# A selective-scan block on eight cores: partition-major arrays, a split convolution, and the weight W_ff finished on POOL at the end

## The chip, the cores and the metric

The kernel runs on the 8 cores of one Trainium2 chip, each with the same program on its own data; cores don't talk to each other. The time of a run is the device time of the slowest core in microseconds (us). Each core has five engines with a queue each: PE (matrix products, transposes), DVE (vector), ACT (activations), POOL (vector, cannot read the PE's accumulators) and SP (issues DMAs). Engines meet only through semaphores. PE writes into PSUM, here one tensor `banks` of 8 banks of 512 float32 per partition; everything else lives in SBUF, 128 partitions wide.

## The reference

Input x is 4 sequences of 1024 tokens with D = 256 channels. All in float32:

```
xn    = layernorm(x)
xc    = silu(causal_conv4(xn) + conv_b)                 # depthwise, 4 taps
delta = softplus(xc Wd^T + bd);  B = xc Wb^T;  C = xc Wc^T     # 16 states
h_n   = exp(-exp(log_a_n) * delta_t) * h_n + delta_t * xc_t * B_n,t  # scan over time
y     = sum_n C_n,t h_n
attn  = (y * sigmoid(xn Wg^T + bg)) Wo^T + bo
w     = int4 rounding of kernel (scale = max|kernel|/7)
ffn   = xn w + bias + (xn a) b
out   = x + attn + ffn
```

## The kernel before

A pair of cores has one sequence: each core computes 512 tokens (MAIN); the core with the second half gets the first half as PREFIX (reversed in time), from which it needs only the state at its end. The other core has zeros there and does the same work. T = 512 tokens are 4 token tiles (`tt`) of 128; 256 channels are 2 halves (`h`) of 128.

**Loads.** SP and ACT issue the loads in order (L277 to L287, L404 to L408). Every array lies in HBM in its natural row order, so that a tile pair of x or a weight matrix reaches a partition in two runs of 1 KB.

**Opening.** PE starts with 32 products of zeros (`keep_busy`, L885, called with `WARM_UPS`), then the low-rank product a b into bank 6 (L891), whose copy `ab_sb` ACT makes at once (L425, ahead of its copy of the transposed xn, L427). Then come transposes of xn (L754), the convolution of channel half 0 on PE (`convolve`, L767: four taps, 512 columns each) for PREFIX and MAIN, and the projections of delta (L782). Half 1 of the convolution is on DVE (L580, L604, L607), its last tap on ACT (L431). ACT's `silu` (L440, L443) makes xc. DVE's `quantise_residual` (L677 to L684) and `quantise_rest` (L688 to L691) turn `kernel` into the weight `Wff` = int4 weight + a b, with scales and splits from POOL (L333 to L354). After `project_bc` (L854), PE transposes u = delta * xc (`turn_u`, L813), computes B of the prefix (`project_bp`, L791), which ACT copies (L505), and starts on the states.

**The loop over 16 states n.** PE: `fill_b(n)` (L801) spreads B_n of the prefix over the partitions in bank 0; `turn_ub(n, h)` (L828, L831) turns u * B_n into a ring of three banks (1 to 3). DVE: `start_state(n, h)` (L625) sums the prefix to the initial state, `scan(n, h)` (L648) does the recurrence. PE turns the scanned states back (`turn_states`, L865), ACT multiplies them with C_n (`times_c`, L471), PE adds them up (`sum_states`, L876). ACT makes the decays (`state_exps`, L461) three states ahead, POOL multiplies the prefix part with u (`times_u`, L360) and with the diagonal of B_n (`times_b`, L372, L375). Each engine's order is fixed by its program text; `fill_b(n+1)` waits for `start_state(n)`, since both use bank 0.

**The linear part.** xn Wff needs 4 token tiles (`linear`, L846), 2 products of 256 columns each. Tiles 0 and 1 stand in the loop at n = 13 and 14 (`FIRST_LINEAR`), ahead of `turn_ub` and `fill_b`; they go to bank 0, ACT copies them out (L532) and POOL adds them to `xb` = x + biases (L400). Tiles 2 and 3 stand in the tail and stay in PSUM, where the output projection (L947) adds to them.

**The tail.** `turn_states`, `sum_states` of the last two states, DVE's gate (L734), 8 output products (L947), DVE's three additions of xb (L741) and three stores (L292).

## Time and profile before

Three runs took 113.21, 112.99 and 113.08 us, median 113.08. The profiled execution took 113.41 us; its span on the slowest core, core 0, is 111.9 us, and 1.5 us lie around it.

| engine | busy us | share of the span | instructions |
|---|---|---|---|
| PE | 103.5 | 93% | 672 |
| DVE | 88.5 | 79% | 163 |
| ACT | 79.4 | 71% | 136 |
| POOL | 77.0 | 69% | 107 |

The span cut in 40 slices of 2.8 us: busy tenths of the engines, the clock granted to PE in tenths, and the DMA engines' busy share.

```profile
PE   3999997999987999999999999999999999998970
DVE  0086677797979887899999999999999976796350
ACT  0066545149695999999999999999999992553200
POOL 3009306780809499999999999999999999920000
PEclk9999999999996569999999999999999999999999
DMA  1889400000000000000000000000000000000013
```

Read it from left to right: loads in the first 14 us, an opening to about 45 us in which no engine but PE is full, the state loop to about 98 us in which all four are, and a tail. PE's clock shows a stretch below full between 33.6 and 42 us.

### The profile page before, as it was taken

Reading aid. Unit: us, or ns where it says so; the run is one execution under the profiler, and the core shown is the slowest. Engines: PE = TensorE matmul, PEld = TensorE weight load, DVE = VectorE, ACT = ScalarE, POOL = GpSimd, SP = SyncE. Lnnn points to the kernel's source line nnn. Section 1 sums busy time; section 2 is a strip of 40 time slices with the busy share of each in tenths; the row PEclk is TensorE's granted clock in tenths of the full one; section 3 lists DMA queues with packets and bytes.
Section 4 is the critical chain, followed back from the end, with each engine's and each line's share of the span. In section 5 each row is a group of like instructions: output and inputs, shape, how many; then the busy total and the mean of one; then the engine's idle time right before and its main releaser. Section 6 shows DMA issues by size and latency. Waiting matters only on the chain.

```text
span 111.9 us, 2520 instructions; the slowest of 8 cores (109.9 to 111.9 us)
## 1 busy us (share of the span) xinstructions
PE 103.5 (93%) x672; PEld 81.1 (73%) x672; DVE 88.5 (79%) x163; ACT 79.4 (71%) x136; POOL 77.0 (69%) x107
## 2 busy tenths in 40 slices
PE   3999997999987999999999999999999999998970
PEld 1334654444586846998999989989999899978750
DVE  0086677797979887899999999999999976796350
ACT  0066545149695999999999999999999992553200
POOL 3009306780809499999999999999999999920000
PEclk9999999999996569999999999999999999999999
DMA  1889400000000000000000000000000000000013
GB/s 50 221 192 322 104 11 3 0 0 0 3 0 9 0 0 0 0 6 0 0 3 6 0 0 0 0 9 0 0 0 9 0 0 0 0 6 0 0 63 125
DMA packets 3756, 3.19 MB, mean 28 GB/s; under 512 B 912, under 2 KB 3600, under 8 KB 3744
## 3 DMA queue, kind: packets, MB, share of 16 engines
q1 hardware_dynamic: 2656, 2.23, 7.0%
q10 hardware_dynamic: 1088, 0.81, 2.7%
q8 instruction: 6, 0.10, 0.3%
q14 instruction: 6, 0.05, 0.1%
HBM read 2.51 MB, written 0.52 MB: 27 GB/s over the span
## 4 chain that ended last, share of the span: by engine, by line
PE 88%; issue 4%; ACT 2%; DVE 1%; POOL 0%; ACTq 0%; DVEq 0%; POOLq 0%
PE banks L876 13%; PE banks L865 12%; PE banks L828 11%; PE banks L885 9%; PE banks L831 8%; PE banks L801 7%; PE banks L767 6%; PE banks L782 6%; PE banks L839 4%; PE banks L947 3%; PE banks L791 2%; PE banks L846 2%; PE banks L854 2%; PE banks L813 1%; PE banks L891 1%
## 5 line engine op out<-in xcount | busy, mean ns | idle before, releaser
L360 POOL TENSOR_TENSOR exps<-exps,u 128x1024 f32<-128x1024 f32 (+1 forms) x18 | 38.7, 2154 | 3.9 <-ACT exps L461 3.9
L648 DVE TENSOR_TENSOR_SCAN hist<-exps,h,banks 128x512 f32<-128x512 f32 (+1 forms) x32 | 38.2, 1233 | 0.5 <-DVE exps L625 0.5
L461 ACT ACTIVATE exps<-steps,a_col 128x1024 f32<-128x1024 f32 x32 | 36.8, 1263 | 0.0
L471 ACT ACTIVATE hc_tok<-banks,bc_tok 128x256 f32<-128x256 f32 x64 | 27.1, 599 | 6.4 <-PE banks L865 6.4
L625 DVE SCALAR_TENSOR_TENSOR exps<-exps,prefix_counts_sb,banks 128x512 f32<-128x512 f32 x32 | 22.6, 740 | 3.8 <-PE banks L801 3.8
L876 PE MATMUL banks<-ident_sb,hc_tok 128*128 128x128 f32 x128 | 18.3, 276 | 1.0 <-ACT hc_tok L471 0.4
L865 PE MATMUL banks<-ident_sb,hist 128*128 128x128 f32 x128 | 17.0, 273 | 0.1
L828 PE MATMUL banks<-b_diag,u_tok 128*128 128x128 f32 x112 | 17.1, 275 | 0.0
L876 PEld LDWEIGHTS banks<-ident_sb,hc_tok 128*128 128x128 f32 x128 | 13.9, 141 | 3.9 <-issue 2.9
L865 PEld LDWEIGHTS banks<-ident_sb,hist 128*128 128x128 f32 x128 | 14.5, 140 | 1.1 <-issue 1.1
L828 PEld LDWEIGHTS banks<-b_diag,u_tok 128*128 128x128 f32 x112 | 14.9, 191 | 0.1
L831 PE MATMUL banks<-ident_sb,ub_tok 128*128 128x128 f32 x72 | 13.8, 289 | 0.0
L375 POOL TENSOR_SCALAR ub_tok<-u_tok,bc_tok 128x256 f32<-128x256 f32 x23 | 11.4, 508 | 0.8 <-ACT u_tok L508 0.8
L885 PE MATMUL banks<-warm 128*128 128x512 bf16 x34 | 10.2, 469 | 1.7 <-POOL warm L308 1.7
L801 PE MATMUL banks<-ident_sb,bp_tok 128*128 128x128 f32 x64 | 10.1, 283 | 0.9 <-ACT bp_tok L505 0.8
L372 POOL TENSOR_SCALAR b_diag<-ident_sb,bc_tok 128x128 f32<-128x128 f32 x28 | 10.4, 391 | 0.0
L831 PEld LDWEIGHTS banks<-ident_sb,ub_tok 128*128 128x128 f32 x72 | 9.8, 152 | 0.8 <-issue 0.8
L885 PEld LDWEIGHTS banks<-warm 128*128 128x128 bf16 x34 | 3.9, 116 | 7.2 <-issue 5.2
L801 PEld LDWEIGHTS banks<-ident_sb,bp_tok 128*128 128x128 f32 x64 | 7.6, 142 | 1.3 <-issue 1.3
L782 PE MATMUL banks<-xc,WdT 128*128 128x512 f32 x16 | 7.3, 597 | 0.7 <-ACT xc L443 0.7
L767 PE MATMUL banks<-xn,taps 128*128 128x512 f32 x16 | 7.4, 597 | 0.2 <-issue 0.2
L551 DVE BATCH_NORM_STATS2 stats<-x_tok 128x6 f32<-128x256 f32 x8 | 2.8, 411 | 5.8 <-DMA x_tok<-x 5.8
(105 smaller groups left out, 117.7 us busy)
## 6 DMA issues: line engine op xcount, KB each, us to landing
x_tok<-x SPq DMA_DIRECT2D x2, 256.0 KB, 6.0
x_tok<-x ACTq DMA_DIRECT2D x2, 256.0 KB, 6.2
kern_sb<-kern ACTq DMA_DIRECT2D x1, 256.0 KB, 8.3
WdT<-wd_t SPq DMA_DIRECT2D x1, 256.0 KB, 8.2
bias_sb<-bias SPq DMA_DIRECT2D x1, 256.0 KB, 8.0
WgT<-wg_t SPq DMA_DIRECT2D x1, 256.0 KB, 7.9
WoT<-wo_t SPq DMA_DIRECT2D x1, 256.0 KB, 8.2
out<-xn_tok SPq DMA_DIRECT2D x1, 256.0 KB, 2.9
```

Source lines behind the costliest of these rows:

```text
L360: nc.gpsimd.tensor_tensor(eu, eu, u[:, PREFIX, halves], ALU.mult).then_inc(eu_ready, halves.stop - halves.start)
L461: nc.scalar.activation(exps[:, n % EXPS, h].rearrange("p c t -> p (c t)"), steps[:, h].rearrange("p c t -> p (c t)"), ACT.Exp, scale=a_col ...
L471: ins = nc.scalar.activation(hc_tok[:, n % 2, tt], hT_ps[:, tt], ACT.Identity, scale=bc_tok[:, tt, STATE + n:STATE + n + 1])
L625: nc.vector.scalar_tensor_tensor(out=eu, in0=eu, scalar=prefix_counts[:], in1=b_ps, op0=ALU.mult, op1=ALU.mult, accum_out=h0[:, n, h:h + 1 ...
L648: nc.vector.tensor_tensor_scan(hist_slot(n)[:, h, tok], decays(n, h)[:, tok], ub_ps(i)[:, tok], start, ALU.mult, ALU.add).then_inc(scanned, 1)
L767: ins = nc.tensor.matmul(conv_ps(c), taps[:, k], conv_tokens(c, h, k), start=(k == 0), stop=(k == TAPS - 1))
L801: ins = nc.tensor.transpose(b_ps[:, tt * P:(tt + 1) * P], bp_tok[:, tt, n:n + 1].broadcast_to([P, P]), ident[:])
L828: nc.tensor.matmul(ub_ps(i)[:, tt * P:(tt + 1) * P], u_tok[:, tt, h * P:(h + 1) * P], b_diag[:, n % TOKS, tt], start=True, stop=True)
L831: ins = nc.tensor.transpose(ub_ps(i)[:, tt * P:(tt + 1) * P], ub_tok_slot(n)[:, tt, h * P:(h + 1) * P], ident[:])
L865: ins = nc.tensor.transpose(hT_ps[:, tt, h * P:(h + 1) * P], hist_slot(n)[:, h, tt * P:(tt + 1) * P], ident[:])
L876: ins = nc.tensor.matmul(y_ps(j)[:, h, t * P:(t + 1) * P], hc_tok[:, n % 2, 2 * j + t, h * P:(h + 1) * P], ident[:], is_transpose=True, st ...
L885: nc.tensor.matmul(banks[:, bank], warm[:, 0:P], warm[:], start=True, stop=True)
```

## The change

It has seven parts, made together.

1. The host lays x, the weights and the output out by partitions, so that the views in the kernel lose their `rearrange` and a load has one run of 2 KB per partition.
2. `WARM_UPS` goes from 32 to 27.
3. MAIN's channel half 0: PE convolves only the first 256 tokens. The other 256 go to `late_acc`: last tap on ACT, three taps on DVE after `convolve_main`.
4. ACT copies `ab_sb` after it has normalised MAIN, not ahead of the transposed xn.
5. PE does `project_bp` ahead of `turn_u`; DVE, not ACT, copies `bp_tok`. ACT copies u tiles 0 and 1 first, without waiting for DVE; DVE then reads these two tiles from SBUF.
6. The end of the quantisation (three DVE instructions) becomes four POOL instructions behind its last `times_u`.
7. `linear` leaves the loop: no copy by ACT, no addition by POOL. All four tiles are computed in the tail and stay in PSUM (banks 3, 3, 0, 1).

```diff
-    WARM_UPS = 32
+    WARM_UPS = 27
+    LATE = T // 2
-    x_in = dram("x", [2, T, D])
+    x_in = dram("x", [2, P, TT, D])
-    kern_in = dram("kern", [D, D])
+    kern_in = dram("kern", [P, HALVES, D])
...
-    out = dram("out", [T, D], "ExternalOutput")
+    out = dram("out", [P, TT, D], "ExternalOutput")
-        out_tile = lambda tt: banks[:, (0, 0, 3, 1)[tt], (tt == 1) * D:((tt == 1) + 1) * D]
+        out_tile = lambda tt: banks[:, (3, 3, 0, 1)[tt], (tt == 1) * D:((tt == 1) + 1) * D]
 # POOL, behind times_u(STATE - 1)
+            pool.wait_ge(residual_ready, 1)
+            link(nc.gpsimd.tensor_scalar(q_val[:], q_val[:], -QMAX - 1.0, QMAX, ALU.max, ALU.min))
+            link(nc.gpsimd.tensor_scalar(q_val[:], q_val[:], 1.0, ROUND, ALU.mult, ALU.add))
+            link(nc.gpsimd.tensor_scalar(q_val[:], q_val[:], -ROUND, s_q, ALU.add, ALU.mult))
+            pool.wait_ge(ab_copied, 1)
+            nc.gpsimd.tensor_tensor(Wff[:].rearrange("p h d -> p (h d)"), q_val[:], ab_sb[:],
+                                    ALU.add).then_inc(wff_ready, 1)
             pool.wait_ge(rest_loaded, 16 * 2)
...
-            for tt in range(COPIED):
-                pool.wait_ge(linear_copied, tt + 1)
-                pool.wait_ge(xb_link, 1)
-                nc.gpsimd.tensor_tensor(xb[:, tt], xb[:, tt], linear_sb[:, tt], ALU.add).then_inc(xb_ready, 1)
 # ACT
             normalise(PREFIX, range(TT - 1, TT))
-            act.wait_ge(ab_done, 1)
-            nc.scalar.copy(ab_sb[:], ab_ps).then_inc(ab_copied, 1)
...
             last_taps(PREFIX)
             normalise(MAIN, range(TT // 2))
+            act.wait_ge(ab_done, 1)
+            nc.scalar.copy(ab_sb[:], ab_ps).then_inc(ab_copied, 1)
...
+                if c == MAIN and h == 0:
+                    act.wait_ge(conv_done, 2)
+                    nc.scalar.activation(xc[:, c, 0, 0:T - LATE], conv_ps(c)[:, 0:T - LATE], ACT.Silu,
+                                         bias=col(CONV_B, 0))
+                    act.wait_ge(late_done, 1)
+                    nc.scalar.activation(xc[:, c, 0, T - LATE:T], late_acc[:], ACT.Silu).then_inc(xc_ready, 1)
...
             last_taps(MAIN)
+            act.wait_ge(xt_ready[1], 1)
+            nc.scalar.activation(late_acc[:], xT_ps(MAIN, 0)[:, T - LATE:T], ACT.Identity, bias=col(CONV_B, 0),
+                                 scale=col(TAP + PAD, 0)).then_inc(late_last_tap, 1)
...
-            act.wait_ge(bp_done, 1)
-            nc.scalar.copy(bp_tok[:], bp_tok_ps).then_inc(bp_ready, 1)
-            for j in reversed(range(PAIRS)):
-                act.wait_ge(ub_first, 2 * (PAIRS - j))
-                nc.scalar.copy(u_tok[:, 2 * j:2 * j + 2].rearrange("p t d -> p (t d)"), u_tok_ps(j)
-                               ).then_inc(u_tok_ready, 1)
+            act.wait_ge(u_turned, 2)
+            nc.scalar.copy(u_tok[:, 0:2].rearrange("p t d -> p (t d)"), u_tok_ps(0)).then_inc(u_tok_ready, 1)
+            act.wait_ge(ub_first, 2)
+            nc.scalar.copy(u_tok[:, 2:4].rearrange("p t d -> p (t d)"), u_tok_ps(1)).then_inc(u_tok_ready, 1)
 # DVE
+            dve.wait_ge(late_last_tap, 1)
+            for k in range(PAD):
+                s = PAD - k
+                ins = nc.vector.scalar_tensor_tensor(out=late_acc[:], in0=xT_ps(MAIN, 0)[:, T - LATE - s:T - s],
+                                                     scalar=col(TAP + k, 0), in1=late_acc[:],
+                                                     op0=ALU.mult, op1=ALU.add)
...
+            dve.wait_ge(bp_done, 1)
+            nc.vector.tensor_copy(bp_tok[:], bp_tok_ps).then_inc(bp_ready, 1)
             times_b_first()
-            quantise_rest()
...
 # PE
-                    ins = nc.tensor.matmul(conv_ps(c), taps[:, k], conv_tokens(c, h, k),
+                    ins = nc.tensor.matmul(conv_ps(c)[:, 0:width], taps[:, k], conv_tokens(c, h, k)[:, 0:width],
...
             project_bc()
+            project_bp()
             turn_u()
-            project_bp()
...
             for n in range(STATE - 1):
-                if FIRST_LINEAR <= n:
-                    pe.wait_ge(h0_ready, HALVES * (n + 1))
-                    linear(n - FIRST_LINEAR, linear_ps)
-                    turn_ub(n + 1, 1)
-                    fill_b(n + 1)
-                else:
-                    fill_b(n + 1)
-                    turn_ub(n + 1, 1)
+                fill_b(n + 1)
+                turn_ub(n + 1, 1)
...
             pe.wait_ge(scanned, HALVES * (STATE - 1))
-            linear(2, out_tile(2))
+            linear(0)
+            linear(1)
             turn_states(STATE - 1, 0)
             sum_states(STATE - 2, 0)
             sum_states(STATE - 2, 1)
+            turn_states(STATE - 1, 1)
+            pe.wait_ge(h0_ready, HALVES * STATE)
+            linear(2)
             sum_states(STATE - 1, 0)
-            turn_states(STATE - 1, 1)
-            linear(3, out_tile(3))
+            linear(3)
             pe.wait_ge(wo_loaded, 16)
             sum_states(STATE - 1, 1)
```

## Rows read from the trace of the kernel before

**Rows 1.** Spans of the cores and their mean granted clock.

```profile
core 0: 111.9 us, clock 0.969
...
core 3: 110.2 us, clock 1.000
```

**Rows 2.** The chain of waits, core 0: start us, length us, what.

```profile
1.73 9.64 PE banks L885 x32
...
13.45 0.43 PE banks L885 x2
...
21.45 3.43 PE banks L767 x8
...
93.22 0.87 PE banks L876 x8
...
95.63 0.87 PE banks L846 x4
...
105.03 3.47 PE banks L947 x16
```

**Rows 3.** The same chain on core 2.

```profile
10.15 1.06 PE banks L891 x4
...
18.28 1.96 PE banks L782 x4
...
30.83 1.06 PE banks L813 x8
31.90 1.71 PE banks L791 x16
```

**Rows 4.** Timeline, ACT, core 0: start, length, engine, line, operation, count, idle before.

```profile
12.52 0.59 ACT L425 COPY ab_sb<-banks 128x512 f32<-128x512 f32 x1 [2.28 <-PE banks L891]
...
24.98 0.69 ACT L440 ACTIVATE xc<-banks,cols_sb 128x512 f32<-128x512 f32 x1 [0.44 <-PE banks L767]
...
32.24 2.17 ACT L461 ACTIVATE exps<-steps,a_col 128x1024 f32<-128x1024 f32 x2
...
35.69 1.08 ACT L508 COPY u_tok<-banks 128x512 f32<-128x512 f32 x2
...
45.26 1.57 ACT L471 ACTIVATE hc_tok<-banks,bc_tok 128x256 f32<-128x256 f32 x4 [0.21 <-PE banks L865]
```

**Rows 5.** Timeline, DVE and POOL, core 0, end of the loop.

```profile
93.39 0.75 DVE L625 SCALAR_TENSOR_TENSOR exps<-exps,prefix_counts_sb,banks 128x512 f32<-128x512 f32 x1 [1.81 <-PE banks L801]
93.66 0.76 POOL L393 TENSOR_TENSOR bias_sb<-bias_sb 128x256 f32<-128x256 f32 x1
...
97.90 0.75 DVE L625 SCALAR_TENSOR_TENSOR exps<-exps,prefix_counts_sb,banks 128x512 f32<-128x512 f32 x1 [0.72 <-PE banks L801]
```

**Rows 6.** Timeline, ACT, core 3.

```profile
43.88 1.54 ACT L471 ACTIVATE hc_tok<-banks,bc_tok 128x256 f32<-128x256 f32 x4
```

**Rows 7.** Timeline, DVE, core 3.

```profile
96.45 0.75 DVE L625 SCALAR_TENSOR_TENSOR exps<-exps,prefix_counts_sb,banks 128x512 f32<-128x512 f32 x1 [0.72 <-PE banks L801]
```

**Rows 8.** Timeline, DVE, core 0, opening.

```profile
22.61 0.74 DVE L607 SCALAR_TENSOR_TENSOR conv_acc<-banks,cols_sb,conv_acc 128x511 f32<-128x511 f32 x1
...
24.11 1.58 DVE L679 SCALAR_TENSOR_TENSOR q_res<-q_hi,sc,q_res 128x512 f32<-128x512 f32 x1
...
30.18 1.51 DVE L704 TENSOR_TENSOR u<-steps,xc 128x512 f32<-128x512 f32 x2
```

**Rows 9.** Timeline, POOL, core 0, opening.

```profile
21.01 0.69 POOL L347 TENSOR_SCALAR q_hi<-kern_sb,sc 128x512 f32<-128x512 f32 x1 [0.18 <-POOL sc L344]
21.86 0.62 POOL L350 TENSOR_SCALAR q_hi<-q_hi 128x512 f32<-128x512 f32 x1 [0.16 <-POOL q_hi L347]
...
42.65 2.38 POOL L360 TENSOR_TENSOR exps<-exps,u 128x1024 f32<-128x1024 f32 x1
```

**Rows 10.** Stretches of core 0: busy us by engine, granted clock, DMA share, GB/s.

```profile
3.00:4.00 1.00, 1.00 (x4) 0.41 (x3) 0.00 (x0) 0.00 (x0) 0.00 (x0) 1.00 1.08 331
36.00:39.00 3.00, 3.00 (x13) 2.87 (x14) 2.58 (x5) 2.85 (x6) 1.41 (x3) 0.50 0.01 3
```

More of the change, by code:

```diff
@@ L233, in build_program @@
         quant_link = sem("quant_link")
+        residual_ready = sem("residual_ready")
         wff_ready = sem("wff_ready")
@@ L268, in build_program @@
         s0, s_lo, s_res, s_all, s_q, s_inv, ns_hi, ns_lo, s_neg = (sc[:, i:i + 1] for i in range(9))
-        x_tiles = [x_in[c].rearrange("(t p) d -> p t d", p=P) for c in (PREFIX, MAIN)]
+        x_tiles = [x_in[c] for c in (PREFIX, MAIN)]
         block = ctx.enter_context(nc.Block())
@@ L291, in _ @@
                 sp.wait_ge(out_ready, n + 1)
-                sp.dma_start(out_tiles[:, first_tile:first_tile + tiles], y_out[:, first_tile:first_tile + tiles]
+                sp.dma_start(out[:, first_tile:first_tile + tiles], y_out[:, first_tile:first_tile + tiles]
                              ).then_inc(out_stored, 16)
@@ L683, in quantise_residual @@
                                                              op0=ALU.mult, op1=ALU.add))
-                quant_link_to(nc.vector.scalar_tensor_tensor(out=q_val[:], in0=q_res[:], scalar=s_inv, in1=q_val[:],
-                                                             op0=ALU.mult, op1=ALU.add))
-            def quantise_rest():
-                quant_link_to(nc.vector.tensor_scalar(q_val[:], q_val[:], ROUND, -ROUND, ALU.add, ALU.add))
-                quant_link_to(nc.vector.tensor_scalar(q_val[:], q_val[:], -QMAX - 1.0, QMAX, ALU.max, ALU.min))
-                dve.wait_ge(ab_copied, 1)
-                nc.vector.scalar_tensor_tensor(out=Wff[:].rearrange("p h d -> p (h d)"), in0=q_val[:], scalar=s_q,
-                                               in1=ab_sb[:], op0=ALU.mult, op1=ALU.add).then_inc(wff_ready, 1)
+                nc.vector.scalar_tensor_tensor(out=q_val[:], in0=q_res[:], scalar=s_inv, in1=q_val[:],
+                                               op0=ALU.mult, op1=ALU.add).then_inc(residual_ready, 1)
             def prefix_steps(h):
@@ L841, in project_gate, with linear @@
                 ins.then_inc(gate_done, 1)
-            def linear(tt, into):
+            def linear(tt):
                 pe.wait_ge(wff_ready, 1)
                 for h in range(HALVES):
-                    ins = nc.tensor.matmul(into, own_tokens(MAIN, h)[:, tt * P:(tt + 1) * P], Wff[:, h],
-                                           start=(h == 0), stop=(h == HALVES - 1 and tt < COPIED))
-                if tt < COPIED:
-                    ins.then_inc(linear_done, 1)
+                    nc.tensor.matmul(out_tile(tt), own_tokens(MAIN, h)[:, tt * P:(tt + 1) * P], Wff[:, h],
+                                     start=(h == 0 and tt != 1), stop=False)
             def project_bc():
@@ L947, in project_out @@
                     ins = nc.tensor.matmul(out_tile(tt), yg[:, h, tt * P:(tt + 1) * P], WoT[:, h],
-                                           start=(h == 0 and tt == 0), stop=(h == HALVES - 1 and tt != 0))
+                                           start=False, stop=(h == HALVES - 1 and tt != 0))
                 if tt > 0:
@@ L990 @@
     r = run_bass_kernel_spmd(nc, per_core, core_ids=list(range(CORES)))
-    halves = [r.results[core]["out"] for core in range(CORES)]
+    halves = [r.results[core]["out"].transpose(1, 0, 2).reshape(T, D) for core in range(CORES)]
     return np.concatenate(halves, axis=0).reshape(batches, L, D)
```

81 lines of the change are left out of this document (40 added, 41 removed).

## The prediction

> **What bounds the kernel now.** The first view to read is that of the spans of the cores [rows 1]: core 0 is the slowest with 111.9 us, core 3 has 110.2 us, at a mean clock of 0.969 against 1.000. The metric is the slowest core, so the sum is made on core 0, with the others as a test of what a shift in the opening is worth.
>
> Second, the chain of waits of core 0. It is PE for 88% of the span, and nearly without a gap; so the reader must ask, stretch by stretch, whether PE works or another engine has it wait. It opens with 32 products of zeros that take 9.64 us, although two of them at full rate take 0.43 [rows 2]. On core 2 the same warm-ups were over at 10.15 us, 1.22 before core 0's 11.37 (1.73 + 9.64), and its first delta projection started at 18.28 [rows 3], where core 0's starts at 19.50. So an earlier end of the warm-ups goes through the whole early opening undiminished.
>
> Third, the timelines of ACT and DVE. In the loop the balance is delicate. ACT's first `times_c` starts at 45.26 [rows 4] and the DVE's last `start_state` at 97.90 [rows 5]: 52.64 between them. On core 3 it is 43.88 [rows 6] to 96.45 [rows 7], 52.57. The DVE's start of the loop differs more between the two cores, but the end of the loop follows ACT. I take this as the loop's law: its end is the first `times_c` plus 52.6, as long as PE's text is that of before.
>
> **The change, part by part, on core 0.**
>
> Fewer warm-ups: 5 x 0.215 = 1.08 us [rows 2], so they end at 10.29 and the low-rank product at 11.35 (its 1.06 [rows 3]). The transposes need 1.02, the two filler products 0.43: 12.80. Before, the convolution began at 14.05, as ACT had copied `ab_sb` at 12.52 ahead of xn [rows 4]; with this copy (0.59) out of the way xn is there before 12.8. The convolution starts at 12.83, 1.22 earlier, the first delta projection at 18.28, where core 2 had it, and ends at 20.2. The moved copy lies in ACT's idle time ahead of the first silu.
>
> The split convolution: PE's four taps in 3.43 us [rows 2] become 1.72. But xc of MAIN now waits for DVE. A tap over 511 tokens takes 0.74 [rows 8]; one over 256 costs between 0.37 and 0.74, I take 0.5, nearer the half. With two links of 0.1 three make 1.6 to 1.7. `convolve_main` ended at 23.35, now at 22.1 to 22.2, so the late half is done at 23.7; a short silu (half of 0.69 plus start, 0.45) gives xc at 24.2. Before, the silu ended at 25.67 [rows 4]. PE, which comes to this point at 23.7, idles for 0.7 and starts the MAIN projections at 24.4 in place of 26.6: 2.2 gained, of which this part gave 1.0. If each tap costs the whole 0.74, the loss is 0.8.
>
> B of the prefix ahead of `turn_u`: projections 24.4 to 27.8, `project_bc` to 29.5, `project_bp` 1.71 [rows 3] to 31.2, `turn_u` 1.06 [rows 3] to 32.3. The other condition of `turn_u` is u on DVE: 30.18 + 1.51 = 31.69 before [rows 8]. DVE comes to the residual 0.4 later (23.7, not 23.3), but its second step, which took 1.58 instead of 0.74 beside a POOL subtraction [rows 8], now runs after that subtraction, and the wait for delta of 0.5 is gone. u is ready at about 30.6, ahead of PE. ACT's first exponentials started at 32.24 [rows 4], now at 30.0 (2.2 earlier, like delta), and are done at 32.2. So ACT copies u at 32.4, not at 35.69 [rows 4]. From this copy to the first `times_c` ACT ran 9.57 us, 0.21 of it a wait for PE. That gives 41.7 now and 45.26 before: 3.6 earlier.
>
> PE's own side of this stretch: `fill_b(0)` at 32.3, DVE's four products in two parts until 33.9, `turn_ub(0)` from 34.0, two gates of 1.7 and the transposes; the first state is turned at about 40.5. So it is there when ACT wants it. DVE loses `quantise_rest` (3.0 us, which stood ahead of its first `start_state`), and is early by over 4 us.
>
> Here one rule bears. The row: that step of 1.58 with two SBUF inputs beside a POOL instruction, where a tap with one PSUM input took 0.74 [rows 8]. The Trainium skill ("SBUF — State Buffer", section "Who interferes with whom") says that DVE and POOL share a port pair, that copies and `tensor_scalar` between SBUF operands can take it in their two-port modes, and that the second to come waits for the whole instruction of the first; this case's trace agrees for the pair of SBUF inputs. By it, DVE's products of u tiles 0 and 1, which now read SBUF, wait for POOL's `times_u(0)`, and `turn_ub(0)` starts near 35.4, not 34.0. By either figure ACT's 41.7 holds, and the sum moves by 0.3 at most.
>
> No linear part in the loop: DVE sat idle for 1.81 ahead of state 14 and for 0.72 ahead of state 15 [rows 5], each time for `fill_b`, which stood behind `linear` (0.87 [rows 2]) and `turn_ub`. Both go, 2.5 us, as DVE has work without a gap ahead of them. The last `start_state` comes at 97.90 - 3.6 - 2.5 = 91.8.
>
> The tail grows. PE must now turn the last states and do four linear tiles: 3.47 (4 x 0.87 [rows 2]); two groups of `turn_states` and four of `sum_states`, 0.44 each (two of them take 0.87 [rows 2]), 2.6; and the output, 3.47 [rows 2]. That is 9.6 us from the start of `linear(0)`. Free for it PE is about 1.8 after the last `start_state`, 93.6. But Wff comes from POOL: its last `times_u` ended about 93.66 [rows 5]; it is earlier by 3.3 (its state 2 started at 42.65 [rows 9] and now near 39.35, bound by ACT's exponentials), 90.4. Three instructions of 512 columns at a pitch of 0.85 (21.01 to 21.86 [rows 9]) and an addition at half of 2.38 [rows 9] make 3.75: Wff at 94.2. Bounds: 3 x 0.72 + 1.0 = 3.2 if nothing waits, 3 x 1.5 + 1.66 = 6.2 if each is held up like POOL's subtraction. I take the low middle, since DVE in this stretch runs on one SBUF input each. `linear(0)` at 94.3, PE's end at 103.9. Before it was 108.50 (105.03 + 3.47 [rows 2]), and 3.4 follow it. xb is ready at 98, needed at 102.
>
> The layout: with runs of 1 KB the loads already moved 331 GB/s [rows 10]. On the slowest core the normalised PREFIX was ready at 10.5 and PE now wants it at 11.35. So 2 KB runs gain nothing there, and a load later by up to 0.8 costs nothing; on both sides I put 0, with 0.3 as the end of either. The stores keep their sizes.
>
> **Sum.** Span 103.9 + 3.4 = 107.3, that is 4.6 less than 111.9. The profiled execution took 113.41, 0.33 over the median of the runs; taken off the median, 113.08 - 4.6 gives 108.5 us.
>
> **The rivals.**
>
> POOL's end is late (chance 0.12). For it: POOL was busy for nearly all of the loop, and its new chain is serial. Against: it has no idle wait in it. At the upper bound of 6.2 Wff comes at 96.6 and everything after moves by 2.4: 110.9; the middle of this case is 109.8.
>
> The clock (0.13). On core 0 it was granted at 0.50, that is 1.2 GHz in place of 2.4, from about 34.4 to 40.2 [rows 10], after a stretch of narrow products and idle time; core 3 had none of it. The new opening has as many narrow products and an idle time of about 1.3 at 32.7. Half clock over 5.8 us then puts off 2.9 us of PE's work; the first state is turned near 42.5, ACT starts 0.8 to 1.2 later, and some of this is hidden by the wait for Wff: 109.5.
>
> DVE becomes the bound of the opening (0.08): the late taps at 0.74 and slowed once, the residual slowed as before. u is then ready at 33 in place of 30.6, `turn_u` 1.8 later: 110.3.
>
> Port waits as in the rule above, on DVE's products (0.05): 108.8.
>
> The other side (0.05): the half clock returns inside the loop. In it PE works 3.55 of each 3.71 us, so that a state at half clock costs 3.4 us more. From the second such state on (6.8 over 4.6) the kernel is slower than before; with two it takes 115.3. For it: the clock did fall once on core 0. Against: no core shows it below full once the loop runs, and the loop gets denser.
>
> The change does nothing (0.02): a part of the opening that I have not seen holds the loop's start, and the tail eats the 2.5 of the loop; 113.1.
>
> **The numbers.** The forecast has 0.55, with its own range of 107.7 to 109.4 (POOL's end 0.5 to either side, the opening 0.5). The rivals at 109.5 to 110.9 bring the range to 107.4 to 110.6; what it leaves out is the slower case, the null case, the worst of POOL's, and a larger gain, some 0.17. No difference means within 0.2%, 0.23 us, about what a measurement of this kernel can tell: 0.02. Slower 0.05, faster 0.93.
>
> **What would show it.** The chain has the low-rank product at 10.3 and the first delta projection at 18.3; an idle PE of 0.7 ahead of the MAIN projections that DVE releases. ACT's copy of u starts near 32.4 and its first `times_c` near 41.7. DVE's last `start_state` is 50.1 after that. PE then waits for POOL's Wff, by under a microsecond, near 94.2. The forecast is wrong if the first `times_c` is later than 43, if the last `start_state` follows it by 52 or more, or if PE idles for 2 us ahead of `linear(0)`.

## The result and the profile after

The changed kernel takes 112.82 us, median of 20 runs (111.74 to 113.17), against 113.17 (112.69 to 113.59) for the kernel before: ratio 0.9952, 95% interval 0.9931 to 0.9973. That is a gain of 0.35 us. Forecast were 4.6 us and a time of 108.5.

The spans of the cores, from the profiled execution (112.86 us), tell at once where to look:

```profile
core 0: 108.5 us, clock 0.997
core 1: 111.2 us, clock 0.954
...
core 3: 107.7 us, clock 1.000
```

Core 0 has 108.5 us where it had 111.9 [rows 1], and seven of eight cores lie between 107.7 and 108.7. Core 1 has 111.2, and its mean granted clock is 0.954. The metric is that core. In the page (slices of 2.8 us) it shows as a low clock from the 12th to the 15th slice, and the chain of waits, nearly all PE before, is now shared with POOL:

```profile
PE   3999997979997999999999999999999999949990
...
POOL 3045416753745699969999999999999999896000
PEclk9999999999965559999999999999999999999999
...
POOL 41%; PE 39%; issue 6%; ACT 6%; DVE 5%; POOLq 0%; DVEq 0%; ACTq 0%
```

Two stretches of core 1, and the same of core 0 (columns as in [rows 10]: the third number from the end is the granted clock):

```profile
30.00:31.00 1.00, 1.00 (x12) 1.00 (x11) 1.00 (x4) 0.99 (x3) 0.00 (x0) 1.00 0.00 0
31.00:32.00 1.00, 1.00 (x9) 1.00 (x8) 0.16 (x2) 1.00 (x2) 0.00 (x0) 0.69 0.00 0
32.00:41.00 9.00, 8.31 (x28) 5.77 (x28) 5.59 (x11) 7.43 (x10) 6.79 (x9) 0.50 0.00 0
41.00:42.00 1.00, 1.00 (x8) 1.00 (x7) 0.00 (x0) 0.73 (x3) 1.00 (x2) 0.69 0.00 0
```

```profile
32.00:41.00 9.00, 7.06 (x42) 4.83 (x41) 8.25 (x15) 8.74 (x13) 8.10 (x10) 1.00 0.00 0
```

On core 1 the clock was granted at 0.50 from about 31.4 to 41.6 us, 10.3 us in all. On the slowest core of before (core 0) it was 6.8 us, about 34.3 to 41.1, and these cost far less, as shown below:

```profile
34.00:35.00 1.00, 1.00 (x8) 1.00 (x7) 1.00 (x3) 0.42 (x1) 1.00 (x2) 0.64 0.00 0
...
41.00:42.00 1.00, 1.00 (x7) 0.62 (x6) 0.77 (x1) 1.00 (x2) 1.00 (x3) 0.95 0.00 0
```

I call such a stretch at half clock (1.2 GHz) a fall.

Each run lists the clock and span of every core, so the falls can be counted. In some executions, whatever the kernel, several cores show a mean clock of 0.84 to 0.92 and the time is some per cent longer; these are left out of the counts, mean spans and ratios. The table has the executions of cores by mean granted clock (full is 0.99 or more); for each class the number of cores and their mean span. The 46 runs of the kernel before are those made beside the experiments. The time at half clock is twice the missing share times the span: 0.984 is about 3.5 us of it, 0.969 is 6.9, 0.954 is 10.2.

| kernel | runs | full | 0.984 | 0.969 | 0.954 |
|---|---|---|---|---|---|
| before | 46 | 69: 110.05 | 97: 109.66 | 202: 111.35 | none |
| changed | 20 | 93: 108.22 | 29: 109.76 | 10: 109.21 | 28: 111.14 |

In every one of these runs at least one core of eight has a fall, and the time is that core's: before, the slowest core had 0.969 in all 46 runs; in 16 of 20 runs of the changed kernel it had 0.954, in the four fastest of them (111.74 to 112.02) 0.984. A core without a fall gained 1.8 us, the slowest one 0.55 (medians 111.7 and 111.15).

The classes differ by more than the fall. PE's warm-ups end at another time on each core, and with them the first delta projection. Here it is on a core with and one without a fall, before (cores 0 and 3) and changed (cores 1 and 0):

```profile
19.50 1.95 PE L782 MATMUL banks<-xc,WdT 128*128 128x512 f32 x4 [0.68 <-ACT xc L443]
18.80 1.96 PE L782 MATMUL banks<-xc,WdT 128*128 128x512 f32 x4 [0.68 <-ACT xc L443]
```

```profile
18.68 1.95 PE L794 MATMUL banks<-xc,WdT 128*128 128x512 f32 x4 [0.68 <-ACT xc L448]
18.09 1.96 PE L794 MATMUL banks<-xc,WdT 128*128 128x512 f32 x4 [0.68 <-ACT xc L448]
```

In the profile of before the four cores whose warm-ups ended last (19.36 to 19.57) are the four at 0.969; the others lie at 18.28 to 18.80. In the changed kernel's profile core 1 is the latest of eight. So I also count from each core's own first delta projection. To its first `times_c` a core takes 25.1 us without and 25.8 with the fall before, and 23.6 and 26.3 after the change; to the end of its span 91.5 and 92.3 before, 90.3 and 92.5 after. By itself the fall costs about 0.75 before and 2.3 after the change; the rest of the 1.3 and 2.9 between the classes matches the later warm-ups (the cores with such a fall start 0.7 later in both profiles).

Now the timelines, against the rows of before. First the opening of core 0, which had no fall there (mean clock 0.997); ACT answers to [rows 4], DVE to [rows 8], POOL to [rows 9]:

```profile
23.62 0.42 ACT L442 ACTIVATE xc<-late_acc 128x256 f32<-128x256 f32 x1
...
32.45 0.59 ACT L513 COPY u_tok<-banks 128x512 f32<-128x512 f32 x1
...
41.75 1.55 ACT L476 ACTIVATE hc_tok<-banks,bc_tok 128x256 f32<-128x256 f32 x4
```

```profile
21.88 1.65 DVE L676 SCALAR_TENSOR_TENSOR late_acc<-banks,cols_sb,late_acc 128x256 f32<-128x256 f32 x3
...
33.14 1.45 DVE L640 TENSOR_SCALAR ub_tok<-u_tok,bc_tok 128x256 f32<-128x256 f32 x2 [0.23 <-ACT u_tok L513]
```

```profile
31.44 2.50 POOL L357 TENSOR_TENSOR exps<-exps,u 128x512 f32<-128x512 f32 x2 [2.26 <-ACT exps L466]
```

xc is there at 24.04, u is copied at 32.45, the first `times_c` (L476) starts at 41.75. Then the same on core 1, with its fall:

```profile
24.19 0.42 ACT L442 ACTIVATE xc<-late_acc 128x256 f32<-128x256 f32 x1
...
34.33 0.58 ACT L513 COPY u_tok<-banks 128x512 f32<-128x512 f32 x1 [1.42 <-PE banks L823]
...
45.00 1.57 ACT L476 ACTIVATE hc_tok<-banks,bc_tok 128x256 f32<-128x256 f32 x4 [0.95 <-PE banks L873]
```

```profile
35.02 0.61 DVE L640 TENSOR_SCALAR ub_tok<-u_tok,bc_tok 128x256 f32<-128x256 f32 x2 [0.65 <-ACT u_tok L513]
...
42.49 0.75 DVE L628 SCALAR_TENSOR_TENSOR exps<-exps,prefix_counts_sb,banks 128x512 f32<-128x512 f32 x1 [2.06 <-PE banks L811]
```

Up to xc core 1 is 0.6 later, since its warm-ups ended later; then `turn_u` at half clock costs 1.4 of waiting (ACT's idle time ahead of the copy), and the first `times_c` waits 0.95 more for PE: 45.00, that is 3.25 behind core 0. Last, the end of the loop and the tail of core 0, answering to [rows 5]:

```profile
90.67 1.96 POOL L390 TENSOR_SCALAR q_val<-q_val 128x512 f32<-128x512 f32 x1
...
91.75 0.72 DVE L628 SCALAR_TENSOR_TENSOR exps<-exps,prefix_counts_sb,banks 128x512 f32<-128x512 f32 x1
...
92.79 0.62 POOL L391 TENSOR_SCALAR q_val<-q_val 128x512 f32<-128x512 f32 x1 [0.16 <-POOL q_val L390]
...
94.50 1.26 POOL L394 TENSOR_TENSOR Wff<-q_val,ab_sb 128x512 f32<-128x512 f32 x1 [0.21 <-POOL q_val L392]
...
95.91 1.97 PE L856 MATMUL banks<-Wff,xn 128*128 128x256 f32 x8 [2.10 <-POOL Wff L394]
...
102.07 3.62 PE L952 MATMUL banks<-WoT,yg 128*128 128x256 f32 x16
```

POOL's first instruction of the moved quantisation (L390, the clip) takes 1.96 us where I had 0.85, Wff comes at 95.76, and `linear(0)` (L856) starts after an idle time of 2.10 that POOL ends. On core 1 each of these is 2.8 to 3.25 later (its last `start_state` is at 95.00, `linear(0)` at 98.71).

### The profile page after: what moved, and what is told of

It reads as the page before. It is cut to its first block, busy times and chain, and to the rows that moved or that the text cites. A ratio compares the mean times of both kernels' runs of the same rounds, so it can differ in the third digit from the quotient of the medians.

```text
span 111.2 us, 2509 instructions; the slowest of 8 cores (107.7 to 111.2 us)
## 1 busy us (share of the span) xinstructions
PE 102.2 (92%) x667; PEld 81.9 (74%) x667; DVE 86.0 (77%) x164; ACT 79.0 (71%) x135; POOL 79.7 (72%) x109
## 4 chain that ended last, share of the span: by engine, by line
POOL 41%; PE 39%; issue 6%; ACT 6%; DVE 5%; POOLq 0%; DVEq 0%; ACTq 0%
POOL exps L357 26%; PE banks L893 8%; POOL b_diag L369 7%; PE banks L849 5%; POOL ub_tok L372 4%; PE banks L856 3%; PE banks L779 3%; PE banks L794 3%; PE banks L952 3%; PE banks L841 3%; PE banks L803 2%; ACT exps L466 2%; DVE conv_acc L610 2%; POOL q_val L390 2%; PE banks L823 2%
## 5 line engine op out<-in xcount | busy, mean ns | idle before, releaser
L476 ACT ACTIVATE hc_tok<-banks,bc_tok 128x256 f32<-128x256 f32 x64 | 27.1, 600 | 7.6 <-PE banks L873 7.6
L372 POOL TENSOR_SCALAR ub_tok<-u_tok,bc_tok 128x256 f32<-128x256 f32 x23 | 10.8, 481 | 1.1 <-ACT u_tok L515 1.1
L893 PE MATMUL banks<-warm 128*128 128x512 bf16 x29 | 9.4, 495 | 1.7 <-POOL warm L305 1.7
L893 PEld LDWEIGHTS banks<-warm 128*128 128x128 bf16 x29 | 3.4, 120 | 6.8 <-issue 5.5
L794 PEld LDWEIGHTS banks<-xc,WdT 128*128 128x128 f32 x16 | 2.9, 189 | 4.9 <-issue 4.9
```

Source lines behind the costliest of these rows:

```text
L476: ins = nc.scalar.activation(hc_tok[:, n % 2, tt], hT_ps[:, tt], ACT.Identity, scale=bc_tok[:, tt, STATE + n:STATE + n + 1])
L893: nc.tensor.matmul(banks[:, bank], warm[:, 0:P], warm[:], start=True, stop=True)
```

## The experiments

Fourteen kernels, in the order in which they ran. "Time" is the median of a kernel's runs, the ratio is to the kernel before on the same chip. For e6, e13 and e14 no ratio is given; there the clocks and spans of the cores are compared. Mean spans are by clock class as in the table above.

My first theory: the gain is there on every core, and the falls of the clock keep it from the slowest one. The rival: POOL's late Wff keeps it on all cores, and the clock matters little.

**e1: fillers where PE is idle.**

```
             project_delta(PREFIX, 1)
+            keep_busy(4, 3)
             project_delta(MAIN, 0)
...
             fill_b(0)
+            keep_busy(3, 8)
             turn_ub(0, 0)
```

> The changed kernel with 11 products of zeros put where its PE sits idle in the opening: 3 ahead of the MAIN delta projections (idle 0.8 us), 8 ahead of turn_ub(0,0) (idle 1.9 us). Clock theory: the time is that of whichever core has its clock fall between about 31 and 41 us; a core without the fall has a span of 108.2. Idle time is part of what makes it fall, so the fillers make falls rarer or shorter: cores at a clock of 0.954 (28 of 160 before) become fewer, and the time goes from 112.8 to 110 - 111.5. Rival (POOL theory: the slow clip instruction of POOL holds the end on every core, the clock matters little): the time stays at 112.8 and no core's span changes by more than 0.2.

Measured: 112.28, ratio 0.9892 (0.9831 to 0.9953). In 48 executions of a core not one had 0.954; 8 had 0.969, at 110.61, and 33 were full at 108.17, as before the edit. The one run whose cores had 0.984 at worst took 110.80. The fillers make the falls shorter and cost a full core nothing; the ratio's interval still overlaps that of the changed kernel (0.9931 to 0.9973), the count of the falls is the clear result. The time lies above the 110 to 111.5 of the clock theory, since one core of eight with 0.969 is enough for 112.2.

**e2: fillers in the narrow projections too.**

```
             project_bc()
+            pe.wait_ge(prefix_delta_ready, 2)
+            keep_busy(0, 2)
             project_bp()
+            keep_busy(0, 2)
             turn_u()
```

> As the kernel with fillers in the idle places, and two more products of zeros behind each of the two groups of narrow projections (project_bc, project_bp), which cost 0.86 us at full clock on PE's path to turn_u. Clock theory: if the narrow products matter for the fall and idle time alone does not, the falls go only here; spans without a fall are 109.0, the time then 110.7. If falls stay as in the changed kernel, the time is 113.6. POOL theory: 113.6 in any case.

Measured: 111.64, ratio 0.9867 (0.9831 to 0.9903); 34 cores full at 109.18, 6 at 0.984 with 109.92. Each core is 1.0 slower than the changed kernel's full cores, and the kernel is 1.2 us faster. This is work added to every core that pays on the slowest. The rival, 113.6 in any case, is out. The cores at 0.984 set the time in four of the five runs, and in the profiled one (core 0) the fall is not in the opening: PE waits 2.10 for Wff, and the clock is at half from about 96.8 to 100.2, in the tail.

**e3: the clip on DVE.**

```
-                nc.vector.scalar_tensor_tensor(out=q_val[:], ...).then_inc(residual_ready, 1)
+                quant_link_to(nc.vector.scalar_tensor_tensor(out=q_val[:], ...))
+                nc.vector.tensor_scalar(q_val[:], q_val[:], -QMAX - 1.0, QMAX, ALU.max, ALU.min
+                                        ).then_inc(residual_ready, 1)
...
-            link(nc.gpsimd.tensor_scalar(q_val[:], q_val[:], -QMAX - 1.0, QMAX, ALU.max, ALU.min))
```

> The changed kernel with the clip of the weights (POOL's first of four instructions behind its last times_u, 1.96 us in the trace) moved to DVE, as the last step of the residual in the opening (0.72 us). Wff is then ready 2.0 us earlier, and linear(0) is no longer held by POOL but by PE, 0.1 to 0.4 us later than that. POOL theory: every core gains 1.6 to 2.0, time 111.0. Clock theory: the same gain on each core, since the tail is the same at either clock, but the time still follows the cores with the fall: 111.0 to 111.3, with the gap between cores of clock 0.954 and 1.0 still at 2.9. What tells them apart is that gap. If the DVE step delays u, 0.3 of the gain is lost.

Measured: 112.61, ratio 0.9921 (0.9877 to 0.9965). Full cores have 106.79, 1.43 less than 108.22; those at 0.954 have 109.96, 1.2 less than 111.14, and the gap between the two is 3.2, not gone. So POOL's clip costs 1.2 to 1.4 by either class, and the gap between the classes stays. (By the profile, from each core's own start, three cores pay about 4 for the fall here and one 2.1, so its price is not the same on every core.) But the time went down by only 0.2 from the 112.82 of the changed kernel, and the two ratios' intervals overlap: the runs spread from 111.14 to 113.10. The 0.954 cores number 41 of 88 here, 28 of 160 in the changed kernel, and lie between 109.0 and 111.5, so that the slowest of several sets the time; why there are more of them is not shown. Part of the clip's gain is also lost in the opening, as core 0 shows on DVE and on POOL:

```profile
26.29 0.75 DVE L700 SCALAR_TENSOR_TENSOR q_val<-q_res,sc,q_val 128x512 f32<-128x512 f32 x1
27.14 1.30 DVE L702 TENSOR_SCALAR q_val<-q_val 128x512 f32<-128x512 f32 x1
28.37 2.31 DVE L708 TENSOR_TENSOR_SCAN steps<-prefix_delta,banks 128x511 f32<-128x511 f32 x2
30.61 0.66 DVE L715 TENSOR_TENSOR u<-steps,xc 128x512 f32<-128x512 f32 x1
```

```profile
26.49 3.09 POOL L378 TENSOR_TENSOR u<-prefix_delta,xc 128x512 f32<-128x512 f32 x2 [2.90 <-ACT prefix_delta L452]
```

The clip (L702) takes 1.30 us, beside POOL's `times_u` (26.49 to 29.58), where the instruction ahead of it took 0.75 and I had expected 0.72. It did so on all eight cores, and the same clip took 1.30 in the kernel before as well (L689, beside `times_u`). u's product comes later by it, ACT's copy of u starts at 33.39 in place of 32.45, and the first `times_c` at 42.69 in place of 41.75. Of these 0.9, 0.2 are later warm-ups (first delta projection 18.32 against 18.09), and 0.7 of the gain is given back before the loop begins. At the end POOL's three instructions without the clip (the last one is shown) let `linear(0)` start at 94.64 with no wait for POOL, in place of 95.91:

```profile
93.21 1.28 POOL L393 TENSOR_TENSOR Wff<-q_val,ab_sb 128x512 f32<-128x512 f32 x1 [0.21 <-POOL q_val L391]
```

**e4: fillers in the kernel before.**

```
             project_bc()
+            pe.wait_ge(prefix_delta_ready, 2)
+            keep_busy(0, 2)
             turn_u()
             project_bp()
+            keep_busy(3, 4)
...
+                    if n == 0:
+                        keep_busy(7, 5)
                     fill_b(n + 1)
```

> The kernel before with 11 products of zeros in its opening: 2 behind project_bc, 4 behind project_bp, 5 ahead of fill_b(1), places where its PE waits for 0.3, 0.8 and about 1 us on a core at full clock. Clock theory: in the kernel before a fall costs 1.6 of the span of the slowest core (111.8 against 110.2), less than the 2.9 of the changed kernel; without falls the time goes from 113.2 to about 111.9. The difference between the two kernels without falls is then 1.7 to 2.0, not the 0.35 that was measured. POOL theory: no change, 113.2.

Measured: 112.42, ratio 0.9936 (0.9910 to 0.9963). All 72 cores are at full clock, mean 110.23. So 11 products of zeros alone bring the kernel before to as good a time as the whole change (the ratios' intervals overlap). The gain is 0.7, not the forecast 1.3, as the slowest of eight full cores still has 110.9. Against e2, in which the changed kernel is nearly without falls, the difference is 0.8 in time and 1.05 on a full core; I had said 1.7 to 2.0, without e2's fillers' own 0.95.

So the clock theory holds: the falls, and not POOL alone, kept the gain from the slowest core. The next question was which part brings the longer fall. Theory A: the split convolution (part 3). Theory B: the order of the projections and the wait ahead of `turn_ub` (part 5).

**e5: the convolution of MAIN whole on PE.** The edit takes out `late_acc` with its ACT and DVE instructions, and the second half of the silu:

```
-                width = T if c == PREFIX else T - LATE
+                width = T
```

> The changed kernel with the convolution of MAIN's half 0 whole on PE again (no late_acc on ACT and DVE), all else kept. PE then works through the 0.8 us in which it waited ahead of the MAIN projections, and they start about 0.9 later (25.5 in place of 24.6). At full clock a core is 0.7 to 0.9 slower than 108.2. Theory A (the idle time ahead of the MAIN projections and the thinner PE work make the fall start early, at 31.4): cores of mean clock 0.954 vanish, the falls have 0.969 or less as in the kernel before, and the slowest core is at 110.9 or below: 112.5 or less. Theory B (the long fall is due to the wait of 1.9 ahead of turn_ub and the narrow projections in a row): 0.954 stays, 113.3 to 113.7.

Measured: 112.05, ratio 0.9888 (0.9857 to 0.9918). No core has 0.954. 30 are full at 109.47, and 13 have 0.969 at 109.45, the same span. That equality is luck of the start: in the profile the one core at 0.969 is the one whose warm-ups ended first (first delta projection 17.24 against 17.57 to 18.54), and counted from there its fall costs 0.8. The slowest core of three of the six runs is another, at 0.985 with 110.3 to 111.3. Its fall lies in the tail, as on core 4 of the profile:

```profile
97.00:98.00 1.00, 1.00 (x5) 0.78 (x4) 0.00 (x0) 0.00 (x0) 1.00 (x1) 0.71 0.00 0
98.00:100.00 2.00, 2.00 (x10) 1.78 (x9) 0.00 (x0) 0.40 (x2) 1.21 (x1) 0.50 0.00 0
100.00:101.00 1.00, 1.00 (x7) 1.00 (x6) 0.00 (x0) 0.44 (x2) 0.00 (x0) 0.59 0.00 0
```

PE had waited there 1.92 for Wff, `linear(0)` started at 96.14, and the span ended 14.3 later; on core 0, without a fall, 12.6 later (97.13 to 109.7). So a second place for a fall is the wait for POOL at the end, and it costs 1.7.

A full core lost 1.25, more than I said, and the kernel gained 0.8. Part 3 is a gain on each core by itself and a loss on the metric. Theory A is borne out in this: the long falls need the split convolution.

**e6: `turn_u` ahead of `project_bp` again.**

```
             project_bc()
-            project_bp()
             turn_u()
+            project_bp()
```

and the copies of `bp_tok` and u as in the kernel before.

> The changed kernel with turn_u ahead of project_bp again, bp_tok copied by ACT and u copied as in the kernel before; all else kept. At full clock a core should lose the 1.7 of project_bp on ACT's path, less what u is late: 109.5 in place of 108.2. Theory B (two groups of narrow projections in a row, then 1.9 of waiting, make the fall 10.3 us long): the falls are back at 0.969 and cost 1.3 as before, the time is 112.4 to 112.7, no slower than the changed kernel. Theory A: 0.954 stays and the time goes to 113.5 or more.

Measured: one run, 114.15. Its two cores at 0.954 have 112.2 and 112.4, no core in it is full, the others lie between 109.3 and 111.1. With one run the time is a rough one. But 0.954 stays: over all eight executions 16 cores had it, at 112.1 to 112.4, and none was full. Theory B's 112.4 to 112.7 did not come.

**e7: the layout alone, on the kernel before.** All views of HBM arrays as in the changed kernel, nothing else:

```
-    x_in = dram("x", [2, T, D])
+    x_in = dram("x", [2, P, TT, D])
...
```

> The kernel before with the new layout of the arrays in HBM alone (part 1 of the change). Every theory: x lands up to 0.8 us earlier, and as the warm-ups hold PE until 10.2 to 11.4, no core gets faster by more than 0.2; 113.0 to 113.2. If the layout has a gain of its own, 112.5 or less.

Measured: 113.15, ratio 0.9993 (0.9960 to 1.0025); full cores at 109.91, those at 0.969 at 111.25. The part that the change was named for does nothing that can be measured.

**e8: e2 and e3 together.**

> The changed kernel with the clip on DVE and all 15 products of zeros in the opening. The clip alone gave 1.4 on cores at full clock (108.24 to 106.83), the fillers alone cost 0.9 there (109.18) and took away the falls. If both add up, cores are at 107.8, the slowest at 108.6, the time 110.2, the fastest of all. If the clip's 0.8 us on DVE, which makes u late, adds PE idle time and brings falls back, a core at 0.954 has 110 and the time is 111.7.

Measured: two runs, 111.28 and 111.85, ratio 0.9859 (0.9807 to 0.9911). 12 cores are full at 107.01, better than the 107.8 forecast, but three have 0.969 and 110, one 0.984 and 110.2. Falls are back, as the second branch of the expectation had it.

**e9: whole convolution and the clip on DVE** (e5 and e3).

> The changed kernel with the convolution whole on PE and the clip on DVE. The whole convolution alone left cores at full clock at 109.5 and its falls (0.969) cost nothing there; the clip alone gave 1.4 on a core at full clock. If both add up: cores at 108.1, the slowest at 109.0, the time 110.4 to 110.8, the best so far. If the tail is no longer held by POOL, since all is later by 1.3 and PE is then the bound, the clip gives only 0.7 to 1.0: 111.0 to 111.3.

Measured: 109.42 (109.35 to 109.50), ratio 0.9661 (0.9642 to 0.9680). 28 cores are full at 107.23, 12 at 0.967 with 107.58. Spans, profiled execution:

```profile
core 0: 107.7 us, clock 1.000
...
core 2: 107.5 us, clock 0.966
...
core 4: 107.9 us, clock 0.967
```

Against e5 that is 2.2 on a full core and 2.6 in time, where the same clip gave 1.4 and 0.2 in e3. DVE's and PE's timelines of core 0 tell why, and PE's of e5 beside them:

```profile
26.67 0.43 DVE L682 TENSOR_SCALAR q_val<-q_val 128x512 f32<-128x512 f32 x1
27.03 2.33 DVE L688 TENSOR_TENSOR_SCAN steps<-prefix_delta,banks 128x511 f32<-128x511 f32 x2
```

```profile
94.21 1.04 PE L854 MATMUL banks<-ident_sb,hist 128*128 128x128 f32 x8
95.09 1.97 PE L837 MATMUL banks<-Wff,xn 128*128 128x256 f32 x8
```

```profile
94.14 1.04 PE L853 MATMUL banks<-ident_sb,hist 128*128 128x128 f32 x8
97.13 1.97 PE L836 MATMUL banks<-Wff,xn 128*128 128x256 f32 x8 [1.95 <-POOL Wff L394]
```

The clip (L682) now lies ahead of POOL's `times_u`, which starts at 27.00, and takes 0.43. The first `times_c` is where it was in e5 (43.17 against 43.12), so nothing is given back in the opening, and `linear(0)` starts at 95.09 without a wait where e5 had it at 97.13 after 1.95 for POOL: 2.04 of the 2.2. With that wait the falls in the tail are gone as well: no core of 40 has 0.984, where e5 had five of 48, at 110.2 to 111.3. The cores with a fall are 0.35 behind the full ones (107.58 against 107.23). In the profile they are the four whose warm-ups ended first; counted from their first delta projection the fall costs 1.0 there.

**e10: e9 with 8 fillers ahead of `turn_ub(0, 0)`**, as in e1.

> As the kernel with the whole convolution and the clip on DVE, and 8 products of zeros in the wait ahead of turn_ub(0,0). Clock theory: the fillers cost nothing at full clock and make falls rarer; as falls of 0.969 cost little here, the gain is 0 to 0.4. If a fall happens none the less, each filler takes 0.43 in place of 0.215 and the core is later by up to 1.7.

Measured: 109.27, ratio 0.9657 (0.9631 to 0.9683). The falls are down to 0.984 (14 of 40 cores, 107.21). It is the fastest kernel here, though one of its five runs took 109.95, and its interval does not part it from e9.

**e11: parts 6 and 7 undone** in the changed kernel: two linear tiles back in the loop, the quantisation back on DVE.

> The changed kernel with its parts 6 and 7 undone: the end of the quantisation on DVE behind times_b_first, two linear tiles in the loop with ACT's copies and POOL's additions. From the traces: the last start_state then comes 52.6 in place of 50.0 after the first times_c, and from there to PE's end it takes 10.6 in place of 13.7. So on a core at full clock parts 6 and 7 have cost 0.5, and undoing them gives 107.7 in place of 108.2. Against this, the 3 us of DVE ahead of its first start_state come back: if they reach PE's first turned state, the first times_c is later by up to 1.0 and the core is at 108.7. My forecast, which had the tail 1.2 shorter, says 109.4. The cores at 0.954 stay in any case (the split convolution is kept), near 111.

Measured: 112.46, ratio 0.9927 (0.9909 to 0.9944). Full cores have 108.48, 0.26 more than with parts 6 and 7; cores at 0.954 have 110.83, 0.3 less. So these parts gained nothing on the slowest core and next to nothing on a full one: what the loop gave (2.5 us by the sum) went into the tail. With the clip off POOL (e3) they are worth 1.7 on a full core.

**e12: parts 2 and 4 alone**, on the kernel before.

```
-    WARM_UPS = 32
+    WARM_UPS = 27
...
-            act.wait_ge(ab_done, 1)
-            nc.scalar.copy(ab_sb[:], ab_ps).then_inc(ab_copied, 1)
...
             normalise(MAIN, range(TT // 2))
+            act.wait_ge(ab_done, 1)
+            nc.scalar.copy(ab_sb[:], ab_ps).then_inc(ab_copied, 1)
```

> The kernel before with 27 warm-ups and the copy of ab_sb moved (parts 2 and 4 of the change) alone. The sum had 1.22 for this on the core whose warm-ups end last: cores at full clock go from 109.9 to 109.0 or better, the time from 113.2 to 112.0. Against it: falls in the opening become longer than 6.9 us when PE starts it earlier, and the time stays above 112.7.

Measured: 111.94, ratio 0.9891 (0.9867 to 0.9915). That is 1.3 gained, and it alone beats the whole change by 0.9 (the intervals lie apart). That it is so near the sum's 1.22 is in part luck. In the profiles the latest first delta projection moved from 19.57 to 18.70, by 0.87, and the mean of eight cores from 19.06 to 18.26; the two full cores seen have 109.5, only 0.6 less than before, where I had expected 109.0. The rest is the falls: they are at 0.969 and 0.984, on nearly every core, but in the profile 0.969 is on three of the four cores whose warm-ups ended first (17.72, 17.99, 18.27) and no longer on the latest.

Open was what in the split convolution brings the long fall: PE's new wait of 0.8 ahead of the MAIN projections, or the wait of 1.9 ahead of `turn_ub`. Each was filled alone, with the changed kernel otherwise as it is.

**e13: 3 fillers ahead of the MAIN projections.**

> The changed kernel with 3 products of zeros in the wait of 0.8 us ahead of the MAIN projections alone. If the idle time of PE there is what brings the long fall (10.3 us, clock 0.954, from 31.4 on), the cores at 0.954 vanish, as they did with all 11 fillers, and the time is 112.2 or less. If it is the thinner real work (half the convolution) or the later wait, 0.954 stays and the time is 112.8.

Measured: 112.87 over seven runs; 12 of 56 cores have 0.954 and 111.16. Nothing changed: this wait alone is not the cause. (Its one run without a fall took 110.94.)

**e14: 8 fillers ahead of `turn_ub(0, 0)`.**

> The changed kernel with 8 products of zeros in the wait of 1.9 us ahead of turn_ub(0,0) alone. If this wait keeps the fall going for its last third, the falls get shorter (0.969 or 0.984 in place of 0.954) and the time is 112.2 or less. If the fall is set by what comes ahead of 31 us, 0.954 stays; the fillers at half clock then add up to 1.7 us and the time is 113 or more.

Measured: 112.41 over seven runs; no core of 56 has 0.954, nine have 0.969 at 110.71. So without the idle PE of the late wait the last third of the fall does not come. The long fall takes both: the split convolution (e5 takes it away without a filler) and the idle PE ahead of `turn_ub`.

## Why the prediction was wrong, step by step

**Fewer warm-ups, the copy moved.** Right in the mechanism, too large in size: 1.22 forecast, 0.8 on the mean core and 0.87 on the latest by the profile of e12; the 1.3 that e12 gained in time (113.26 to 111.94, ratio 0.9891) holds cheaper falls too. The delta projections started at 18.09 on core 0 and 18.68 on core 1 (forecast 18.28). That this start differs by up to 1.3 between the cores of one run was in the rows (18.28 and 19.50) and not carried over: the slowest core is also a late one.

**The split convolution.** The three late taps took 1.65 together (forecast 1.6 to 1.7), xc came at 24.04 (24.2), and PE idled for 0.8 (0.7). Its worth on a full core was 1.25 by e5, against the 1.0 that I gave. What it does to the clock was not in the step.

**B of the prefix first, ACT's path.** u copied at 32.45 (32.4), the first `times_c` at 41.75 (41.7). DVE's products of the tiles in SBUF took 1.45 beside POOL's `times_u(0)` on core 0 and 0.61 on core 1, where POOL was through; `turn_ub(0)` started at 34.73 against 34.0. The Trainium skill ("SBUF — State Buffer", "Who interferes with whom") says that of the two engines the second to come waits. This pair of rows agrees, at 0.8 us in place of the 1.4 that I had worked out. The wait did not reach ACT's path on a full core.

**The loop.** The last `start_state` followed the first `times_c` by 50.0 us on core 0 (91.75) and on core 1 (95.00); forecast 50.1 and 91.8.

**The tail.** Here a term was mis-sized: POOL's four instructions took 5.1 us (90.67 to 95.76) in place of 3.75, and the whole error is in the clip, a max and a min, at 1.96 against 0.62 to 0.70 for the multiplications and additions of the same shape that I had priced it by. It took 1.96 on each of the eight cores, so I take it as the clip's own price and not as a wait. That made `linear(0)` 1.6 later than forecast (95.91 against 94.3); PE's work behind it took 9.8 us in place of 9.6, and what follows PE's end 2.8 in place of 3.4. Core 0 came out at 108.5, forecast 107.3. By e3 the clip is worth 1.2 to 1.4. Its wait also lets PE idle for 2.1 us ahead of `linear(0)`, and by e2 and e5 a core can then fall to half clock in the tail, for another 1.7. In the changed kernel 23 of the 29 cores at 0.984 have 109.7 to 110.4, 1.5 or more above a full one, and one of them is the slowest core in each of the four fastest runs. That these are falls in the tail is likely but not shown, as its profile has none.

**The clock.** This is the step that made the prediction wrong: its sum takes the slowest core at full clock throughout. I summed on a core that had a fall before and let it have none after, and gave the fall a chance of 0.13, as if it were a matter of one core in one run. Eight cores ran the program, the time is the slowest, and a fall hits at least one of them in every run. Its price was wrong as well: I took 5.8 us of half clock and a cost of 1.0 (109.5 against 108.5). (In the trace the fall of before lasted 6.8 us; rows 10 show only 36 to 39 of it.) Measured were 10.2 us and 2.9 (111.14 against 108.22), of them 2.3 by the fall itself. Before, 6.9 us of it had cost 1.3 (111.35 against 110.05), 0.75 by itself. The difference is mostly the length. At half clock PE loses half of the stretch, 3.4 us before and 5.1 after the change. Of this 0.7 and 2.7 reached the first `times_c`, so 2.7 and 2.4 were hidden in waits that a core at full clock has in any case: before, 0.77 for bp and 1.17 for DVE (core 3), in the changed kernel 1.94 for DVE (core 0). The change moved the start of the fall from 34.3 to 31.4 and its end hardly, and the waits hide no more than before. A core whose fall is only 3.5 us pays nothing at this point (e12: 25.1 us from its first delta projection to `times_c`, as at full clock before). Of the 4.6 forecast 1.2 went to the clip and 2.9 to the slowest core's fall with its later warm-ups; the 0.35 that was measured is close to what remains.

The rival on POOL (0.12) was right that POOL's end is late, and on a full core right in size, by luck: its middle was 1.3 above the forecast (109.8 against 108.5), and core 0 came out 1.2 above it (108.5 against a span of 107.3). But it had each instruction held up a little, where one had three times its price and the others none. The rival on the clock was the right one, too cheap and far too unlikely. Of the other side (half clock inside the loop) no trace shows a case; the second fall came behind the loop. That the layout does nothing was right (e7).

What stays open: what in the split convolution makes the fall start at 31.4, and what picks the core. When the warm-ups end has to do with it: in the profiles the falls of 0.969 are on the four latest cores before and in e7, the falls of e9 on the four earliest, and this was only read off, not varied. PE's work ahead of it is thinner by 1.7 us and filling its wait of 0.8 alone changed nothing (e13); that the work itself is, was not tried by itself. And e6's time rests on one run.

## What to carry to other kernels

Where the time is that of the slowest of eight cores, make the sum for the worst clock that any core shows, before and after alike, and count how many core executions show it: a gain on seven cores is no gain. Compare cores from the same event of their own, here the first delta projection, or a late or early start passes for the price of the fall. A step that thins PE's work ahead of a stretch of narrow products can lengthen the half clock; here it went from 6.8 to 10.3 us, and its price from 0.75 to 2.3, as PE's waits hide only the first part of it. A wait of 2 us for another engine can be followed by a fall, as in the tail of e2 and e5; without the wait, in e9, none was seen there. A few products of zeros in the remaining waits cost a full core nothing in e1 and tell quickly. Take the parts of a change one by one: here two of seven (fewer warm-ups, the moved copy) gave 1.3 us, and the whole gave 0.35; all parts but the split convolution, with the clip on DVE, gave 3.8.

## What the runs showed of the hardware

A max-min `tensor_scalar` of 128 x 512 float32 on POOL took 1.96 us, on all eight cores of the changed kernel; a multiply-add of the same shape took 0.62 to 0.70. On DVE the same clip took 0.43 in e9, where on core 0 POOL's product began only 0.1 us before its end, and 1.30 in e3, beside a product on POOL. The mean granted clock of a core lay near one of four values, 1.000, 0.984, 0.969, 0.954, and which core has which changes from run to run: over the 20 runs each of the eight cores was the slowest at least once. On core 1 of the changed kernel PE fell to half clock at 31.4, within narrow products (16 columns, behind others of 32); its longest wait since 17 us had been 0.8 us, ahead of 24.86. In the tail it fell 0.9 (e2) and 1.3 us (e5) after the end of a wait of 2.1 and 1.9 us. The 27 warm-up products that started at 1.73 took from 7.7 to 8.8 us in one execution, by the core.
